# Latent contexts in two jobs with a bank each, in a decoder layer on eight cores

## The chip, the cores and the metric

The kernel runs on all 8 NeuronCores of one Trainium2 chip. Each core works on its own 256 rows of the batch (two tiles of 128 rows) and no core waits for another. The metric is the device time in microseconds of the slowest core; lower is better. On each core five engines work beside each other: TensorE (PE in the profile, its weight loads PEld), VectorE (DVE), ScalarE (ACT), GpSimd (POOL) and SyncE (SP), which here only issues DMAs. They meet through semaphores.

## The reference

All data are float32. The layer is three blocks, each with a residual and a layer norm behind it.

```
x = layernorm(x + attn(x, memory))          # 8 heads, 3 steps of entmax-1.5 attention over 256 memory rows
x = layernorm(x + xattn(x, ctx_512))        # latent attention, 16 heads, softmax over 64 context rows
x = layernorm(x @ (W * scale).T + bias + x) # dense block
```

The change lies in the second block:

```
kv_rope = kv_c * cos + rotate_half(kv_c) * sin
scores  = einsum('bhsr,bhlr->bhsl', q_r, k_r);  attn = softmax(scores)
ctx_c   = einsum('bhsl,bld->bhsd', attn, kv_rope)       # the contexts
ctx_lat = einsum('bhsd,hkd->bhsk', ctx_c, w_kc_kv)
out     = ctx_lat.reshape(b, s, H * K) @ Wo.T
```

The kernel folds `w_kc_kv` and `Wo` into one matrix of output weights, `latent_o`, ahead of time (jobs "b", line 1244), so that a tile's second block ends with contexts, a copy out of the accumulator banks, and one product with `latent_o`.

## The kernel before

The program of each engine is a fixed list, written out by hand in the strings `TURNS`. Each character names a thread, and each time a thread is named, its next stage is issued: `p` is the preparation of weights, `0` to `3` are the attention of two tiles in two halves of heads, `t` and `u` are what follows for tile 0 and tile 1 (output product of the attention, latent attention, dense block, norms), and `f` is a check of convergence. An engine works through its list in order and stands still where a wait isn't met.

For `t` and `u` the stages on PE are: `project` (lines 1076, 1078), `turn_x` (1088), `queries` in two jobs (1098), `scores_lat` (1111), `turn_probs` in two jobs (1120), `contexts` (1133), `project_lat` (1142, 1145), `turn_dense` (1153) and `dense` (1161, 1164). `keep_warm` adds matmuls on idle data ahead of some of them (1023). Every tile has two accumulator banks for this, `LATENT_BANKS`: banks 6 and 7 for `t`, 0 and 1 for `u`.

The 16 heads lie in 8 chunks of two heads: a chunk has 128 partitions, head 0 on partitions 0 to 63 and head 1 on 64 to 127. A chunk takes 128 columns of a bank, so four chunks fill a bank. `probs_t` holds the transposed softmax in this way. Chunks 0 to 3 were moved out of the banks by ACT (line 666) and chunks 4 to 7 by DVE (line 858).

`contexts` is one job of 8 matmuls over 64 array rows, 64 array columns and 256 streamed columns: for each half of the chunks (`side`), for each of the two batch entries of the tile (`b`), and for the two heads of a chunk (`odd`), which lie in the lower or upper 64 array rows. Results of `odd` 0 go to the tile's first bank and those of `odd` 1 to its second; `side` says whether they go to partitions 0 to 63 or 64 to 127. So each bank is complete only when the whole job is, and the heads stand in another order behind it: the host reorders `xwo` and `kckv` by `latent_head`, so that `latent_o` has the same order. Both copies out of the banks, ACT's (line 669, first bank) and DVE's (line 861, second bank), wait for the end of the job. `project_lat` waits for ACT's copy at its first product with `latent_o` and for DVE's at its fifth.

Each matmul of the program stands in the trace as two MATMUL instructions and two weight loads.

## Time and profile before

| | |
|---|---|
| time of three runs, median (lowest to highest) | 170.81 us (170.31 to 172.66) |
| the profiled execution: its own time | 169.78 us |
| its span on the slowest core, core 7 | 168.2 us |
| spans of all cores | 167.0 to 168.2 us |
| PE busy | 138.5 us (82%) |
| DVE busy | 137.8 us (82%) |
| ACT busy | 94.8 us (56%) |
| POOL busy | 18.1 us (11%) |
| granted TensorE clock, mean of core 7 | 0.963 |

The span runs from the first to the last instruction of a core, and the execution's own time is what the device reports for the whole, here 1.6 us more. Busy shares are means over the whole span. The two latent attentions stand at its end, from about 137 us on, so what a change there does is read from that stretch and from what waits there for what.

### The profile page before, as it was taken

The page shows a single profiled execution, that of the slowest core. Times are in us where ns is not written, and L with a number is a line of the kernel's source. Part 1 is how long each engine was busy: PE and PEld are TensorE (multiplying, and loading weights), DVE is VectorE, ACT ScalarE, POOL GpSimd, SP SyncE. Part 2 cuts the span into 40 slices and gives each one's busy share as a digit, 9 for nine tenths or more (in the row PEclk, how much of TensorE's full clock was granted, in tenths as well). Part 3 has the DMA queues.
Part 4 walks back from the last instruction along what each step waited for, and adds up shares of the span by engine and source line. Part 5 has one row for each costly group of instructions (what it writes and reads, how often), then busy time and mean ns, then how long its engine had stood idle before and what let it go on. Part 6 is the DMA issues. An engine that isn't in the chain of part 4 may idle for free.

```text
span 168.2 us, 3370 instructions; the slowest of 8 cores (167.0 to 168.2 us)
## 1 busy us (share of the span) xinstructions
PE 138.5 (82%) x1045; PEld 115.7 (69%) x1045; DVE 137.8 (82%) x595; ACT 94.8 (56%) x222; POOL 18.1 (11%) x63
## 2 busy tenths in 40 slices
PE   6969998802999897888989989897999979969630
PEld 6948885401769676746879879876798958847510
DVE  1623689999999999999999999999987982885350
ACT  3050345583597967798696975797855722322000
POOL 2300000058000010000000000100010120030110
PEclk9999999985599999999999999999999999999997
DMA  3999999930052000700000060000000000000011
GB/s 63 245 281 334 325 293 209 226 136 2 0 168 88 0 0 4 183 4 2 4 0 0 16 238 4 0 0 0 0 4 4 2 0 4 0 0 4 0 39 39
DMA packets 3239, 12.28 MB, mean 73 GB/s; under 512 B 368, under 2 KB 1136, under 8 KB 2288
## 3 DMA queue, kind: packets, MB, share of 16 engines
q1 hardware_dynamic: 3216, 12.00, 25.2%
q8 instruction: 11, 0.18, 0.4%
q14 instruction: 12, 0.10, 0.2%
HBM read 11.74 MB, written 0.26 MB: 71 GB/s over the span
## 4 chain that ended last, share of the span: by engine, by line
DVE 48%; PE 31%; ACT 8%; issue 7%; POOL 1%; DMA 1%; DVEq 0%; ACTq 0%; POOLq 0%
DVE moments L739 17%; DVE top L707 6%; PE banks L1060 5%; DVE resid L731 5%; PE banks L1098 4%; PE banks L1047 3%; ACT resid L630 3%; PE banks L1078 3%; PE banks L1198 2%; PE banks L1038 2%; PE banks L1145 2%; PE banks L1244 2%; PE banks L1023 2%; ACT resid L623 2%; DMA mem<-mem_dram 1%
## 5 line engine op out<-in xcount | busy, mean ns | idle before, releaser
L739 DVE BATCH_NORM_STATS2 moments<-resid 128x6 f32<-128x512 f32 x72 | 48.2, 691 | 1.8 <-ACT resid L623 0.9
L630 ACT ACTIVATE resid<-resid,neg_u 128x256 f32<-128x256 f32 x84 | 36.7, 505 | 13.4 <-DVE neg_u L770 9.7
L1060 PE MATMUL banks<-weights_t,v 128*128 128x128 f32 x192 | 25.1, 279 | 3.0 <-ACT weights_t L639 2.7
L1060 PEld LDWEIGHTS banks<-weights_t,v 128*128 128x128 f32 x192 | 23.0, 191 | 5.1 <-ACT weights_t L639 4.7
L623 ACT ACTIVATE resid<-banks,neg_low 128x256 f32<-128x256 f32 x48 | 19.0, 480 | 8.3 <-DVE neg_low L725 8.3
L707 DVE MAX8 top<-banks 128x8 f32<-128x256 f32 x48 | 17.8, 415 | 1.9 <-PE banks L1038 1.9
L731 DVE TENSOR_SCALAR resid<-resid,neg_u 128x256 f32<-128x256 f32 x60 | 18.0, 345 | 0.1
L1047 PE MATMUL banks<-consts,resid 128*128 128x128 f32 x96 | 14.5, 280 | 3.3 <-DVE resid L731 3.1
L1038 PE MATMUL banks<-k_t,xi_t 128*128 128x256 f32 x64 | 16.2, 387 | 0.6 <-ACT xi_t L643 0.5
L1047 PEld LDWEIGHTS banks<-consts,resid 128*128 128x128 f32 x96 | 10.6, 141 | 7.3 <-DVE resid L731 5.6
L639 ACT ACTIVATE weights_t<-banks 128x512 f32<-128x512 f32 x24 | 13.9, 594 | 2.5 <-PE banks L1047 2.3
L1023 PE MATMUL banks<-idle 128*128 128x128 f32 x70 | 12.0, 337 | 2.4 <-POOL idle L932 1.4
L1023 PEld LDWEIGHTS banks<-idle 128*128 128x128 f32 x70 | 11.1, 246 | 3.2 <-issue 3.1
L1038 PEld LDWEIGHTS banks<-k_t,xi_t 128*128 128x128 f32 x64 | 11.1, 190 | 2.6 <-ACT xi_t L643 1.6
L911 POOL TENSOR_TENSOR span<-top,neg_low 128x4 f32<-128x4 f32 x12 | 2.4, 197 | 87.8 <-DVE neg_low L725 87.8
L643 ACT ACTIVATE xi_t<-banks 128x256 f32<-128x256 f32 x24 | 9.1, 385 | 3.7 <-PE banks L1060 3.7
L1038 PE MATMUL banks<-k_t,q_t 128*128 128x256 f32 x32 | 8.2, 384 | 0.7 <-ACT resid L623 0.7
L1198 PE MATMUL banks<-x_t,wq 128*128 128x256 f32 x32 | 7.6, 381 | 0.5 <-ACT x_t L500 0.5
L1078 PE MATMUL banks<-wo,xi_t 128*128 128x256 f32 x32 | 7.9, 379 | 0.0
L1038 PEld LDWEIGHTS banks<-k_t,q_t 128*128 128x128 f32 x32 | 5.8, 190 | 2.9 <-issue 2.4
L1235 PEld LDWEIGHTS banks<-wk,xwq 128*128 128x128 f32 x64 | 7.6, 192 | 0.1
L1098 PE MATMUL banks<-row_t,latent_q 128*128 128x128 f32 x64 | 7.6, 276 | 0.1
(131 smaller groups left out, 224.6 us busy)
## 6 DMA issues: line engine op xcount, KB each, us to landing
xwo<-xwo_dram SPq DMA_DIRECT2D x2, 1024.0 KB, 10.5
xwq<-xwq_dram SPq DMA_DIRECT2D x2, 1024.0 KB, 15.8
kcq<-kcq_dram SPq DMA_DIRECT2D x2, 768.0 KB, 14.9
wo<-wo_dram SPq DMA_DIRECT2D x1, 1024.0 KB, 13.7
wq<-wq_dram SPq DMA_DIRECT2D x1, 768.0 KB, 8.6
wqr<-wqr_dram SPq DMA_DIRECT2D x1, 768.0 KB, 20.3
wv<-wv_dram SPq DMA_DIRECT2D x1, 512.0 KB, 10.6
kckv<-kckv_dram SPq DMA_DIRECT2D x1, 512.0 KB, 19.0
```

The lines of the kernel that those rows point to most:

```text
L623: ins_ = nc.scalar.activation(by_head(resid0, j)[:, h, :], bank[:, h % 2, :], ACT.Relu, bias=neg_low[:, j, h:h + 1])._wait_ge(w.bound_step ...
L630: ins_ = nc.scalar.activation(by_head(resid, j)[:, h, :], by_head(resid0, j)[:, h, :], ACT.Relu, bias=neg_u[:, j, h:h + 1])._wait_ge(w.sol ...
L639: nc.scalar.activation(weights_t[:, j, 2 * k:2 * k + 2, :], halves(slots[str(n), ("turn", s, 0, k)]), ACT.Square)._wait_ge(w.weights_turne ...
L707: ins_ = nc.vector.max(top[:, j, h, :], bank[:, h % 2, :])._wait_ge(w.scores_ready[n], pair_count(s, k))
L731: ins_ = nc.vector.tensor_scalar(by_head(resid, j)[:, h, :], by_head(resid0, j)[:, h, :], neg_u[:, j, h:h + 1], 0.0, ALU.add, ALU.max)._wa ...
L739: ins_ = nc.vector.bn_stats(moments[:, j, 2 * k:2 * k + 2, :].rearrange("p h m -> p (h m)"), r.rearrange("p h n -> p n h"))._wait_ge(there ...
L1023: matmul(banks[:, bank, 0:P], idle[:, :], idle[:, :], start=True, stop=True)
L1038: ins_ = matmul(halves(bank)[:, h % 2, :], query, k_t[:, h, :], start=True, stop=True)
L1047: ins_ = transpose(quarters(bank)[:, 2 * (h % 2) + t, :], by_head(resid, j)[:, h, P * t:P * (t + 1)], ident)
L1060: ins_ = matmul(quarters(bank)[:, h % 2, :], v[:, t, P * h:P * (h + 1)], weights_t[:, j, h, P * t:P * (t + 1)], start=(t == 0), stop=(t == ...
L1078: ins_ = matmul(banks[:, one, 0:HID], xi_t[:, j, h, :], wo[:, h, :], start=False, stop=(h == HEADS - 1))
L1098: ins_ = matmul(chunks(j)[:, g, :], latent_q[:, t, P * g:P * (g + 1)], row_t[:, j, t, :], start=(t == 0), stop=(t == CT - 1))
```

## The change

`contexts` becomes two jobs, each for four chunks and one bank. Job `q` makes the chunks 4q to 4q+3 and writes them to the tile's bank `q`; within it a head on the lower 64 array rows goes to partitions 0 to 63 and one on the upper 64 rows to partitions 64 to 127, both in the same bank. The copy of bank `q` waits for job `q` alone. `project_lat` becomes two stages, of four products with `latent_o` each. `latent_head` and the reordering on the host go. The list of PE names two more stages for each of `t` and `u`; the other engines' lists stay.

```diff
-              one("scores_lat"), one("turn_probs", 0, 0), one("turn_probs", 0, 1), one("contexts"), one("project_lat"),
-              one("turn_dense"), one("dense")]
+              one("scores_lat"), one("turn_probs", 0, 0), one("turn_probs", 0, 1), one("contexts", 0, 0),
+              one("contexts", 0, 1), one("project_lat", 0, 0), one("project_lat", 0, 1), one("turn_dense"), one("dense")]
...
-           "tut33u33uututfuututuututuuuf",
+           "tut33u33uututfuuttuttuutuutuuuuf",
...
-                            w.lat_made[j], MADE["contexts", 0, 0]).then_inc(w.lat_moved[j], 1)
+                            w.lat_made[j], MADE["contexts", 0, q]).then_inc(w.lat_moved[j], 1)
...
-                        bank_free(one, c, what)
-                        bank_free(two, c, what)
-                        keep_warm(one, c, what)
-                        for side in range(2):
-                            for b in range(2):
-                                at = slice(XD * b, XD * (b + 1))
-                                for odd in range(2):
-                                    head, to = (slice(XD * n, XD * (n + 1)) for n in (odd, side))
-                                    ins_ = matmul(chunks(j)[to, 4 * odd:4 * odd + 4, at], kv_diag[head, j, b, head],
-                                                  probs_t[j][head, 4 * side:4 * side + 4, at], start=True, stop=True)
-                                    if (b, odd) == (0, 0):
-                                        ins_._wait_ge(*lat_there(j, "probs_out", side))
+                        bank_free(LATENT_BANKS[j][q], c, what)
+                        keep_warm(LATENT_BANKS[j][q], c, what)
+                        half = slice(4 * q, 4 * q + 4)
+                        for b in range(2):
+                            at = slice(XD * b, XD * (b + 1))
+                            for odd in range(2):
+                                head = slice(XD * odd, XD * (odd + 1))
+                                ins_ = matmul(chunks(j)[head, half, at], kv_diag[head, j, b, head],
+                                              probs_t[j][head, half, at], start=True, stop=True)
+                                if (b, odd) == (0, 0):
+                                    ins_._wait_ge(*lat_there(j, "probs_out", q))
...
-                        for g in range(CHUNKS):
+                        for g in range(4 * q, 4 * q + 4):
                             ins_ = matmul(banks[:, one, 0:HID], lat_c_t[j][:, g, :], latent_o[:, g, :], start=False,
                                           stop=(g == CHUNKS - 1))
-                            if g % 4 == 0:
-                                ins_._wait_ge(*lat_there(j, "contexts_out", g // 4))
+                            if g == 4 * q:
+                                ins_._wait_ge(*lat_there(j, "contexts_out", q))
```

PE's list around the contexts of `t` before the change (the name `resid` stands for `probs_t` and for the copied contexts, which share its memory; a row's waits are in brackets, `lat_moved` counts what ACT moved and `row_step` what DVE did):

```order
L1098 MATMUL banks<-row_t,latent_q 128x128 x7
L1133 MATMUL banks<-resid,kv_diag 64x4x64 [waits lat_moved0,row_step0]
L1133 MATMUL banks<-resid,kv_diag 64x4x64 x3
L1133 MATMUL banks<-resid,kv_diag 64x4x64 [waits row_step0]
L1133 MATMUL banks<-resid,kv_diag 64x4x64 x3
L1111 MATMUL banks<-kv_diag_t,resid 64x64 [waits lat_moved1,row_step1,prep_emptied_act]
L1111 MATMUL banks<-kv_diag_t,resid 64x64 x15
```

The same place with the change:

```order
L1092 MATMUL banks<-row_t,latent_q 128x128 x7
L1126 MATMUL banks<-resid,kv_diag 64x4x64 [waits lat_moved0]
L1126 MATMUL banks<-resid,kv_diag 64x4x64 x3
L1126 MATMUL banks<-resid,kv_diag 64x4x64 [waits row_step0]
L1126 MATMUL banks<-resid,kv_diag 64x4x64 x3
L1105 MATMUL banks<-kv_diag_t,resid 64x64 [waits lat_moved1,row_step1,prep_emptied_act]
L1105 MATMUL banks<-kv_diag_t,resid 64x64 x15
```

No instruction has another neighbour; the first matmul has lost its wait for DVE, and the semaphore is now raised after the fourth matmul as well as after the eighth. PE's list around the contexts of `u` before:

```order
L1153 MATMUL banks<-consts,off_mean 128x128 [waits row_step0]
L1153 MATMUL banks<-consts,off_mean 128x128
L1133 MATMUL banks<-resid,kv_diag 64x4x64 [waits lat_moved1,row_step1]
L1133 MATMUL banks<-resid,kv_diag 64x4x64 x3
L1133 MATMUL banks<-resid,kv_diag 64x4x64 [waits row_step1]
L1133 MATMUL banks<-resid,kv_diag 64x4x64 x3
L1161 MATMUL banks<-off_mean,consts 128x256 [waits row_step0,ffn_ready]
L1164 MATMUL banks<-ffn_wt,row_t 128x256 [waits lat_moved0]
L1164 MATMUL banks<-ffn_wt,row_t 128x256
L1142 MATMUL banks<-row,consts 128x256 [waits lat_moved1,prep_emptied_act]
L1145 MATMUL banks<-latent_o,resid 128x256 [waits lat_moved1]
L1145 MATMUL banks<-latent_o,resid 128x256 x3
```

And with the change:

```order
L1147 MATMUL banks<-consts,off_mean 128x128 [waits row_step0]
L1147 MATMUL banks<-consts,off_mean 128x128
L1126 MATMUL banks<-resid,kv_diag 64x4x64 [waits lat_moved1]
L1126 MATMUL banks<-resid,kv_diag 64x4x64 x3
L1126 MATMUL banks<-resid,kv_diag 64x4x64 [waits row_step1]
L1126 MATMUL banks<-resid,kv_diag 64x4x64 x3
L1155 MATMUL banks<-off_mean,consts 128x256 [waits row_step0,ffn_ready]
L1158 MATMUL banks<-ffn_wt,row_t 128x256 [waits lat_moved0]
L1158 MATMUL banks<-ffn_wt,row_t 128x256
L1136 MATMUL banks<-row,consts 128x256 [waits lat_moved1,prep_emptied_act]
L1139 MATMUL banks<-latent_o,resid 128x256 [waits lat_moved1]
L1139 MATMUL banks<-latent_o,resid 128x256 x3
```

Here too only the one wait differs. The two halves of `project_lat` stand next to each other, so no other work comes between them. Line numbers of the changed kernel are 6 or 7 lower from here on.

## Rows read from the trace of the kernel before

**Rows 1.** The page: span of the slowest core.
```profile
span 168.2 us, 3370 instructions; the slowest of 8 cores (167.0 to 168.2 us)
```

**Rows 2.** Chain that ended last, 140 us on: start us, us, what was worked on.
```profile
141.70 1.04 PE banks L1133 x16
142.74 1.14 PE banks L1111 x64
...
151.63 1.04 PE banks L1133 x16
...
154.59 3.47 PE banks L1145 x16
```

**Rows 3.** Timeline of PE: start us, us, instruction, count, [idle before <-releaser].
```profile
137.89 3.81 PE L1098 MATMUL banks<-row_t,latent_q 128*128 128x128 f32 x32
...
143.77 0.70 PE L1142 MATMUL banks<-row,consts 128*128 128x256 f32 x2
144.31 3.62 PE L1145 MATMUL banks<-latent_o,resid 128*128 128x256 f32 x16
148.79 1.20 PE L1120 MATMUL banks<-consts,resid 128*128 128x128 f32 x8 [0.86 <-POOL resid L926]
150.50 0.91 PE L1023 MATMUL banks<-idle 128*128 128x128 f32 x6 [0.51 <-DVE off_mean L820]
...
151.56 1.11 PE L1133 MATMUL banks<-resid,kv_diag 64*64 64x256 f32 x16
...
154.43 3.62 PE L1145 MATMUL banks<-latent_o,resid 128*128 128x256 f32 x16
```

**Rows 4.** Timeline of ACT and DVE around the copies of the contexts.
```profile
142.82 0.60 ACT L669 ACTIVATE resid<-banks 128x512 f32<-128x512 f32 x1 [2.28 <-PE banks L1133]
142.82 0.69 DVE L861 COPY resid<-banks 128x512 f32<-128x512 f32 x1 [0.40 <-PE banks L1133]
...
143.97 0.69 DVE L844 TENSOR_REDUCE row_nmax<-banks 128x8 f32<-128x512 f32 x1 [0.46 <-PE banks L1111]
...
145.42 0.72 ACT L662 ACTIVATE resid<-resid,row_rstd 128x512 f32<-128x512 f32 x1 [2.00 <-DVE resid L845]
...
150.52 0.68 DVE L858 COPY resid<-banks 128x512 f32<-128x512 f32 x1
...
151.66 0.38 ACT L672 ACTIVATE row_t<-banks 128x256 f32<-128x256 f32 x1 [1.59 <-PE banks L1153]
...
152.75 0.60 ACT L669 ACTIVATE resid<-banks 128x512 f32<-128x512 f32 x1 [0.70 <-PE banks L1133]
152.75 0.69 DVE L861 COPY resid<-banks 128x512 f32<-128x512 f32 x1 [1.55 <-PE banks L1133]
```

**Rows 5.** Timeline of PE, four windows that end at 141.88, 142.10, 142.32 and 142.60.
```profile
141.63 0.46 PE L1133 MATMUL banks<-resid,kv_diag 64*64 64x256 f32 x4
141.63 0.68 PE L1133 MATMUL banks<-resid,kv_diag 64*64 64x256 f32 x8
141.63 0.89 PE L1133 MATMUL banks<-resid,kv_diag 64*64 64x256 f32 x12
141.63 1.11 PE L1133 MATMUL banks<-resid,kv_diag 64*64 64x256 f32 x16
```

**Rows 6.** Timeline of PE, line 1244, windows that end at 73.40 and 73.60.
```profile
73.17 0.44 PE L1244 MATMUL banks<-xwo,kckv 128*64 128x256 f32 x2
73.17 0.65 PE L1244 MATMUL banks<-xwo,kckv 128*64 128x256 f32 x4
```

**Rows 7.** Timeline of PE, line 1145, windows that end at 144.50 and 144.60.
```profile
144.31 0.38 PE L1145 MATMUL banks<-latent_o,resid 128*128 128x256 f32 x1
144.31 0.59 PE L1145 MATMUL banks<-latent_o,resid 128*128 128x256 f32 x2
```

**Rows 8.** Timeline of PE, windows that end at 142.75 and 142.81.
```profile
142.68 0.29 PE L1111 MATMUL banks<-kv_diag_t,resid 64*64 64x64 f32 x4
142.68 0.34 PE L1111 MATMUL banks<-kv_diag_t,resid 64*64 64x64 f32 x8
```

More of the change, by code:

```diff
@@ L54 @@
 EARLY_BANKS, LATE_BANKS = (4, 5, 6, 7), (6, 7)
-def latent_head(at):
-    chunk, side = at // 2, at % 2
-    return 2 * chunk + 8 * side if chunk < CHUNKS // 2 else 2 * chunk - 7 + 8 * side
 def prep_jobs():
@@ L806, in later @@
                         made = banks[:, LATENT_BANKS[j][s == 2], 0:HID]
-                        dve.wait_ge(w.lat_made[j], MADE[("project", "project_lat", "dense")[s], 0, 3 * (s == 0)])
+                        dve.wait_ge(w.lat_made[j], MADE[("project", "project_lat", "dense")[s], 0, (PAIRS - 1, 1, 0)[s]])
                         if s == 2:
@@ L861, in later @@
                         nc.vector.tensor_copy(lat_c_t[j][:, half, :], chunks(j)[:, half, :])._wait_ge(
-                            w.lat_made[j], MADE["contexts", 0, 0]).then_inc(w.row_step[j], 1)
+                            w.lat_made[j], MADE["contexts", 0, q]).then_inc(w.row_step[j], 1)
                 def prepare(stage, n):
@@ L1124, in later @@
                     elif stage == "contexts":
-                        bank_free(one, c, what)
-                        bank_free(two, c, what)
-                        keep_warm(one, c, what)
-                        for side in range(2):
-                            for b in range(2):
-                                at = slice(XD * b, XD * (b + 1))
-                                for odd in range(2):
-                                    head, to = (slice(XD * n, XD * (n + 1)) for n in (odd, side))
-                                    ins_ = matmul(chunks(j)[to, 4 * odd:4 * odd + 4, at], kv_diag[head, j, b, head],
-                                                  probs_t[j][head, 4 * side:4 * side + 4, at], start=True, stop=True)
-                                    if (b, odd) == (0, 0):
-                                        ins_._wait_ge(*lat_there(j, "probs_out", side))
-                    elif stage == "project_lat":
-                        bank_free(one, c, what)
-                        if plan.fast:
-                            emptied_of(pe, "b", 3)
-                        keep_warm(one, c, what)
-                        matmul(banks[:, one, 0:HID], ident, row[:, j, :], start=True, stop=False)._wait_ge(
-                            *lat_there(j, "scale_row"))
-                        for g in range(CHUNKS):
@@ new lines, in later @@
+                        bank_free(LATENT_BANKS[j][q], c, what)
[9 more added lines that the diff above has]
+                                    ins_._wait_ge(*lat_there(j, "probs_out", q))
+                    elif stage == "project_lat":
+                        if q == 0:
+                            bank_free(one, c, what)
+                            if plan.fast:
+                                emptied_of(pe, "b", 3)
+                            keep_warm(one, c, what)
+                            matmul(banks[:, one, 0:HID], ident, row[:, j, :], start=True, stop=False)._wait_ge(
+                                *lat_there(j, "scale_row"))
+                        for g in range(4 * q, 4 * q + 4):
@@ L1341 @@
     cos, sin = rope_tables()
-    order = [latent_head(at) for at in range(XH)]
     def columns(a):
@@ L1358 @@
         "ffn_w": by_rows(np.asarray(L0_ffn_weight).T),
-        "xwo": np.asarray(L0_xattn_Wo).T.reshape(XH, P, HID)[order].transpose(1, 0, 2),
-        "kckv": np.asarray(L0_xattn_w_kc_kv)[order].transpose(1, 0, 2),
+        "xwo": np.asarray(L0_xattn_Wo).T.reshape(XH, P, HID).transpose(1, 0, 2),
+        "kckv": np.asarray(L0_xattn_w_kc_kv).transpose(1, 0, 2),
         "wqr": np.asarray(L0_xattn_W_qr).reshape(XH, 2, QS, XR).transpose(2, 1, 0, 3),
```

## The prediction

> **What bounds the kernel now.** I read the page first, for the span of 168.2 us [rows 1], and then the chain that ended last, because only work on it can move the end. Both contexts jobs lie on that chain: 1.04 us from 141.70 and 1.04 us from 151.63 [rows 2]. Behind the first stand the latent scores of the other tile, 1.14 us of PE; near the end stands tile u's product with the output weights, 3.47 us [rows 2]. So a longer or shorter contexts job would move the end at once. An earlier copy out of a bank moves it only if PE now stands waiting for that copy.
>
> The next view was the timeline of PE, for idle time ahead of the product with the output weights. It has none: for tile t the identity product starts at 143.77 and the first product with the weights at 144.31, for tile u that one starts at 154.43, and no idle time is noted ahead of any of them [rows 3]. A gap of 0.86 us appears later, ahead of line 1120, which waits for POOL, and one of 0.51 us ahead of the warming matmuls, which wait for DVE [rows 3]. Neither waits for contexts directly.
>
> The third view was the timeline of ACT and DVE. For tile t both copies start at 142.82 and end at 143.42 (ACT) and 143.51 (DVE), while the first product with the weights starts at 144.31, 0.80 us after the later one [rows 3, 4]. For tile u both start at 152.75 and end at 153.35 and 153.44, and the product starts at 154.43, 0.99 us later [rows 3, 4]. The reader should see that the copies are covered on both tiles: by the scores of u on the one, by the dense block of t on the other.
>
> **The change, part by part.** *The copy of the first bank starts earlier.* The fourth matmul, which is the eighth trace instruction, ends 0.68 us after the job's start, at 142.31, and the last 1.11 us after it, at 142.74; ACT's copy began 0.08 us after that [rows 4, 5]. With its own signal it can start at 142.31 + 0.08 = 142.39, which is 0.43 us sooner. For tile u the job starts at 151.56, so the half ends at 152.24 and the copy can start at 152.32; ACT has been free since 151.66 + 0.38 = 152.04 [rows 3, 4]. So it really does start 0.43 us sooner on both tiles. It gains nothing: PE gets to the product no sooner, and ACT's next work for tile u's softmax waits for DVE until 145.42 in any case [rows 4]. DVE's copy still waits for the eighth matmul; behind it, DVE waits 0.46 us for the scores of line 1111 [rows 4]. If the cover went away, DVE's copy, which is not made earlier, would be late next. Term: 0.
>
> *The first matmul loses its wait for DVE.* On tile u that copy (line 858) ended at 150.52 + 0.68 = 151.20, before the job's start at 151.56; on tile t the job follows the queries of line 1098, which end at 141.70 [rows 3, 4]. The wait was already met on both. Term: 0.
>
> *The eight matmuls take other places.* Their number, shape and weight loads stay: 16 instructions of 64 rows, 64 columns and 256 streamed columns. What counts is how many run at a time. In the trace they start in waves of four instructions: 4, 8, 12 and 16 of them have started before 141.88, 142.10, 142.32 and 142.60, and the modelled end moves by 0.22 us a wave [rows 5]. A wave is two matmuls, one on the lower and one on the upper 64 array rows. A matmul of 128 rows and 64 columns goes alone: two instructions, then two more 0.21 us later [rows 6]. One of 128 rows and 128 columns takes 0.21 to 0.22 us per instruction [rows 7]. So it is the two row halves that run beside each other. The change keeps this: of each two matmuls that follow each other, one is on the lower rows and one on the upper. New is that they now write to different partitions of the same bank, where they wrote to the same partitions of two banks. The nearest row is line 1111, whose first two matmuls also go from lower rows to lower partitions and from upper to upper, and start as four instructions in one wave [rows 8]; but they write to two banks. No row has two row halves writing to one bank. Bounds: at best the waves stay as they are, since no row of 64-row matmuls shows more than four in a wave; at worst the two matmuls of a wave go one after the other and the job has eight waves instead of four, 4 x 0.215 = 0.86 us more on each tile. I take 0, by line 1111, which is nearest in shape and placement.
>
> A rule speaks against this choice. The Trainium skill, TensorEngine Tiling (Array Packing), section Gotcha 1: PSUM Pressure, says that different row tiles write to different banks and cannot access the same one simultaneously; by it the second bound would hold, and its cost stands among the rivals. The Trainium skill's page PSUM — Partial Sum Buffer, section PSUM bank collisions raise a hardware error, says that each bank in each partition is a separate RAM; by that the waves would stay. No run so far shows either for this placement.
>
> *Signals and stages.* Each tile raises its semaphore twice more, after the fourth matmul of contexts and after the fourth product with the weights. The wait in the middle of both jobs was there before. To bound the cost of a boundary I use line 1120, where two jobs of four instructions, each with a wait, take 1.20 us, so 0.150 us per instruction against 3.81 / 32 = 0.119 us in line 1098 [rows 3]; (0.150 - 0.119) x 8 = 0.25 us for two starts, or 0.12 us each. Most of that belongs to waits that are there already. I take 0, and 0.25 us per tile (two boundaries of 0.12) as the upper end, 0.5 us in all.
>
> *Order of heads.* The weights for contexts' output arrive in another order on the host, in the same shapes, with the same DMAs. Term: 0. No DMA, no queue of SP or POOL, and no list of ACT or DVE is passed by anything.
>
> **Sum.** The profiled execution took 169.78 us; 169.78 + 0 + 0 + 0 + 0 = 169.8 us. It is 1.03 us below the median of the three runs, 170.81. As I expect no shift, I predict near that median but slightly towards the quicker runs: 170.7 us.
>
> **Rivals.** *The row halves exclude each other on one bank* (slower). The first contexts job ends 0.86 us later; the scores of u follow it on PE without a gap, the softmax of u on DVE waits for them (0.46 us of idle time), the warming matmuls wait for DVE (0.51 us), and so all of it shifts [rows 2 to 4]. The second job is followed by busy PE up to the end of the product with the output weights, which shifts another 0.86 us. Total 1.72 us: 170.81 + 1.72 = 172.5 us. It decides as soon as the second matmul of a pair waits for the first; if only a part of the streams excludes itself, the price is that part. For it: in [rows 5] and [rows 8] the two halves always write to two banks. Against it: they share no partition. 14%. The rule that would make it so is the one of the Trainium skill's page TensorEngine Tiling (Array Packing) named above.
>
> *The copies did gate PE* (faster). If PE was held by ACT's copy in a way that the idle times don't show, the 0.43 us would come back on each tile: 170.81 - 0.86 = 169.95 us. For it: the copies are released by contexts and needed by the product. Against it: 0.80 and 0.99 us of slack, and DVE's copy starts as late as before. 5%.
>
> *The boundaries cost* (slightly slower). Up to 0.5 us: 171.3 us. For it: line 1120. Against it: waves two and three of contexts, between which a wait stood already, are as far apart as the others [rows 5]. 12%.
>
> *The early copy does not come early.* If the signal of the fourth matmul were seen only with the eighth, ACT would start as before; the time is the forecast's. This is counted there.
>
> My forecast, no shift beyond 0.2 us, has 66%, and 3% are left for what I don't see.
>
> **Numbers.** The runs before spread from 170.31 to 172.66 us. The low end is 169.6 us, a little under the profiled execution and under the faster rival. The high end is 172.5 us, which takes in the first rival and the boundaries. What a measurement here can tell from no change is about 2%, 3.4 us. Every case above is inside that: the largest, 1.72 us, is 1.0%. So within 2% gets 0.95, faster 0.02 and slower 0.03, the last two for what I don't see.
>
> **What would show it.** In the profile after, contexts should still be 16 instructions in about 1.1 us per tile, with starts in four waves of 0.22 us; eight waves and about 1.9 us would be the first rival. ACT's copies should start some 0.4 us before DVE's on both tiles. The product with the output weights should start as long after the scores of u as now, with no idle time ahead of it, and still take 3.6 us. A contexts job of 1.1 us with a time more than 1 us off would mean that something outside these stages has moved, and my reading would be wrong in what I left out.

## The result, and the profile after

The changed kernel takes 172.72 us (median of 20 runs, 171.18 to 174.1), the kernel before beside it 170.94 us. In some executions cores show a lower granted clock and take longer, also in the profiled one (core 3 with 0.949 took 172.1 us, core 1 with 0.977 took 169.0), so the ratio leaves such executions out and the profile is read on core 1. The ratio is 1.0085, with a 95% interval from 1.0064 to 1.0106: slower by 0.85%, or 1.45 us of 170.94. I had predicted 170.7 us and no shift, with a range up to 172.5; the time lies 0.2 us above the range.

PE's timeline on core 1 (start us, us, instruction, count):

```profile
141.73 1.73 PE L1126 MATMUL banks<-resid,kv_diag 64*64 64x256 f32 x14
143.09 0.33 PE L1105 MATMUL banks<-kv_diag_t,resid 64*64 64x64 f32 x4
143.29 0.38 PE L1126 MATMUL banks<-resid,kv_diag 64*64 64x256 f32 x2
143.51 1.10 PE L1105 MATMUL banks<-kv_diag_t,resid 64*64 64x64 f32 x60
...
145.07 3.62 PE L1139 MATMUL banks<-latent_o,resid 128*128 128x256 f32 x16
...
152.34 1.94 PE L1126 MATMUL banks<-resid,kv_diag 64*64 64x256 f32 x16
...
156.05 3.62 PE L1139 MATMUL banks<-latent_o,resid 128*128 128x256 f32 x16
```

Line 1126 is contexts, line 1105 the scores, line 1139 the product with the output weights (1133, 1111 and 1145 before). The same 16 instructions that took 1.11 us on either tile [rows 3, 5] now take 1.94 us on tile u. From the start of contexts to the start of the product it is 145.07 - 141.73 = 3.34 us on tile t, where it was 144.31 - 141.63 = 2.68, and 156.05 - 152.34 = 3.71 us on tile u, where it was 154.43 - 151.56 = 2.87 [rows 3, 5]. That is 0.66 + 0.84 = 1.50 us, beside a loss of 1.45 us. Tile t loses 0.18 us less than tile u, for two reasons. Four score instructions of tile u start at 143.09, before the last two of contexts at 143.29, although they stand behind them in the program; the other 60 take 1.10 us, where all 64 took 1.16. And in the kernel before, the scores started 1.05 us after contexts (142.68 - 141.63 [rows 5, 8]) and most likely waited for DVE's copy of u's queries: in e10 and e11 below, with shorter contexts, they start at the same 1.05 us, and there the trace names that copy. The longer contexts first used up that wait; by an estimate from these numbers this is the rest, some 0.12 us.

The same timeline in windows that end at 141.98, 142.20 and 142.42 shows how contexts start:

```profile
141.73 0.43 PE L1126 MATMUL banks<-resid,kv_diag 64*64 64x256 f32 x2
141.73 0.65 PE L1126 MATMUL banks<-resid,kv_diag 64*64 64x256 f32 x4
141.73 0.86 PE L1126 MATMUL banks<-resid,kv_diag 64*64 64x256 f32 x6
```

A wave still takes 0.22 us, but it holds two instructions where [rows 5] has four. So there are eight waves.

The copies of the two banks, first ACT's on both tiles and then DVE's:

```profile
142.86 0.60 ACT L663 ACTIVATE resid<-banks 128x512 f32<-128x512 f32 x1 [2.21 <-PE banks L1126]
153.47 0.60 ACT L663 ACTIVATE resid<-banks 128x512 f32<-128x512 f32 x1 [0.64 <-PE banks L1126]
143.72 0.69 DVE L855 COPY resid<-banks 128x512 f32<-128x512 f32 x1 [1.19 <-PE banks L1126]
154.34 0.69 DVE L855 COPY resid<-banks 128x512 f32<-128x512 f32 x1 [2.35 <-PE banks L1126]
```

ACT's copy does come early, by 0.86 and 0.87 us against DVE's. But it starts 1.13 us after the start of its contexts block on both tiles, where it was 1.19 us before [rows 3 to 5]: what came of it is that DVE's copy is late. The chain of waits that ended last (start us, us, what was worked on) has contexts at 1.88 us on tile u instead of 1.04 [rows 2], and the product after it as long as before:

```profile
152.41 1.88 PE banks L1126 x16
...
156.21 3.47 PE banks L1139 x16
```

### The profile page after: what moved, and what is told of

It is laid out like the page before. It is cut to its first block, busy times and chain, and to the rows that moved or that the text cites. A ratio compares the mean times of both kernels' runs of the same rounds, so it can differ in the third digit from the quotient of the medians.

```text
span 172.1 us, 3370 instructions; the slowest of 8 cores (168.9 to 172.1 us)
## 1 busy us (share of the span) xinstructions
PE 141.1 (82%) x1045; PEld 117.2 (68%) x1045; DVE 138.1 (80%) x595; ACT 95.0 (55%) x222; POOL 18.1 (11%) x63
## 4 chain that ended last, share of the span: by engine, by line
DVE 46%; PE 33%; ACT 7%; issue 7%; DMA 3%; POOL 1%; SPq 0%; DVEq 0%; ACTq 0%; POOLq 0%
DVE moments L733 17%; DVE top L701 6%; PE banks L1054 5%; DVE resid L725 5%; PE banks L1092 4%; ACT resid L624 3%; PE banks L1041 3%; PE banks L1192 3%; DMA x<-x_dram 3%; PE banks L1072 3%; PE banks L1032 2%; PE banks L1126 2%; PE banks L1139 2%; PE banks L1238 2%; PE banks L1017 2%
## 5 line engine op out<-in xcount | busy, mean ns | idle before, releaser
L1017 PE MATMUL banks<-idle 128*128 128x128 f32 x70 | 11.5, 325 | 2.4 <-POOL idle L926 1.4
L1017 PEld LDWEIGHTS banks<-idle 128*128 128x128 f32 x70 | 10.5, 234 | 3.2 <-issue 3.1
L1192 PE MATMUL banks<-x_t,wq 128*128 128x256 f32 x32 | 8.8, 426 | 0.1
L1192 PEld LDWEIGHTS banks<-x_t,wq 128*128 128x128 f32 x32 | 6.9, 218 | 1.9 <-issue 0.8
```

The lines of the kernel that those rows point to most:

```text
L1017: matmul(banks[:, bank, 0:P], idle[:, :], idle[:, :], start=True, stop=True)
L1192: ins_ = matmul(halves(number)[:, h, :], wq[:, i, t, P * h:P * (h + 1)], x_t[:, t, :], start=(t == 0), stop=(t == CT - 1))
```

## The experiments

The question is why eight waves. I write LL for a matmul from the lower array rows (0 to 63) to the lower partitions, LU for lower rows to upper partitions, and so on. Contexts of the kernel before go LL, UL, LL, UL, LU, UU, LU, UU; those of the change LL, UU, LL, UU and the same again. The first runs set three theories against each other: row halves exclude each other on one **bank** (my first rival), matmuls in opposite **corners** exclude each other, or the order of **rows** decides. The last ones brought a fourth, the **quarters**: LL, LU, UL and UU each run their own instructions one at a time, beside the other three. The runs that change contexts, with the length of one block and the number of its instructions for each quarter (where two times stand in place of a ratio, the kernel ran once):

| run | LL, LU, UL, UU | contexts, us | against the kernel before |
|---|---|---|---|
| before | 4, 4, 4, 4 | 1.11 | |
| change, and again in e8 | 8, 0, 0, 8 | 1.94, 1.95 | 1.0085, 1.0084 |
| e1, two banks for each pair | 8, 0, 0, 8 | 1.95 | 1.0104 (1.0078 to 1.0131) |
| e2, one job, one signal | 8, 0, 0, 8 | 1.94 | 1.0104 (1.0078 to 1.013) |
| e3, order of loops | 4, 4, 4, 4 | 1.11 | 172.29 beside 172.45 us |
| e5, two jobs by row halves | 4, 4, 4, 4 | 1.11 | 1.001 (0.9987 to 1.0032) |
| e9, each row half alone | 4, 4, 0, 0, then 0, 0, 4, 4 | 1.08 each | 175.84 beside 172.68 us |
| e10, change in bfloat16 | 4, 0, 0, 4 | 0.64 | 172.13 beside 172.68 us |
| e11, before in bfloat16 | 2, 2, 2, 2 | 0.43 | 171.97 beside 172.68 us |
| e12, corners in turn, bfloat16 | 2, 2, 2, 2 | 0.42 | 171.18 beside 171.29 us |
| e13, each row half alone, bfloat16 | 2, 2, 0, 0, then 0, 0, 2, 2 | 0.41, 0.42 | 172.97 beside 171.29 us |
| e14, the other corners | 4, 4, 4, 4 | 1.11 | 0.9987 (0.995 to 1.0024) |

**e1: two banks.** One job as in the kernel before, with the heads in the change's order; each pair writes to two banks and still goes LL, UU.

```diff
-for side in range(2):
-    for b in range(2):
-        for odd in range(2):
+for odd, side, b in [(odd, odd ^ turn, b) for turn in range(2)
+                     for b in range(2) for odd in range(2)]:
...
-            head, to = (slice(XD * n, XD * (n + 1)) for n in (odd, side))
-            ins_ = matmul(chunks(j)[to, 4 * odd:4 * odd + 4, at], ...
+    ins_ = matmul(chunks(j)[head, 4 * side:4 * side + 4, at], ...
```

> Contexts in one job again, as before the change, but heads and partitions as in the change (lower array rows to partitions 0 to 63, upper to 64 to 127, natural order of heads). Only the order of the eight matmuls differs from the change: the two of a pair go to different banks. Bank theory (two row halves exclude each other only while both write one bank): waves of four instructions, contexts 1.1 us per tile, time as before, 170.9 us, ratio 1.000. Placement theory (they exclude each other whenever they write to different partition halves, whatever the bank): eight waves, 1.9 us per tile, ratio 1.0085 as the change.

Ratio 1.0104. PE's timeline for contexts of tile u:

```profile
154.49 1.95 PE L1126 MATMUL banks<-resid,kv_diag 64*64 64x256 f32 x16
```

The loss is there with two banks for each pair. The bank is not the cause, and my first rival was right on the number of waves only.

**e2: one job, one signal**, in the change's order, so without its signals, its stages and its early copy.

```diff
-one("contexts", 0, 0), one("contexts", 0, 1), one("project_lat", 0, 0), one("project_lat", 0, 1),
+one("contexts"), one("project_lat"),
```

> As e1_two_banks, one job with one signal at its end, but the matmuls in the order of the change: both of a pair to one bank. Bank and placement theories: eight waves, 1.9 us per tile, ratio 1.0085. Theory that the second signal and the split of the stages cost the time: waves of four, 1.1 us per tile, ratio 1.000. If the earlier copy of the first bank in the change is worth anything, this kernel is slower than the change; if nothing, the same 1.0085.

Ratio 1.0104, contexts 1.94 us on tile u. So the second signal and the split stages are not the cause. Here both copies start together (146.77 on tile t), and yet the product starts 3.35 us after contexts on tile t and 3.70 us on tile u, where the change has 3.34 and 3.71: the early copy saves nothing there.

**e3: the order of rows.** The kernel before with its two loops exchanged, so that four matmuls of one row half follow each other.

```diff
-for side in range(2):
+for odd in range(2):
...
-        for odd in range(2):
+        for side in range(2):
```

> The kernel before with the loops of contexts turned: first the four matmuls on the lower 64 array rows, going in turn to partitions 0 to 63 and 64 to 127 of the first bank, then the four on the upper rows. Row theory (only different row halves can run beside each other): neighbours never differ in rows but once, so eight waves and 1.9 us per tile, about 172.4 us. Theory that any two different quarters of the array can run beside each other: 1.1 us per tile, about 170.9 us.

172.29 us beside 172.45; contexts take 1.11 us on both tiles. This order of rows doesn't matter, and the row theory falls. By the quarters, PE doesn't keep to the program's order here: the matmuls of the upper rows stand behind four others and start with them.

**e5: two jobs by row halves.** The change's jobs and signals with the heads of the kernel before; job q takes the matmuls of row half q.

```diff
+head, half = slice(XD * q, XD * (q + 1)), slice(4 * q, 4 * q + 4)
...
+    for side in range(2):
+        to = slice(XD * side, XD * (side + 1))
+        ins_ = matmul(chunks(j)[to, half, at], kv_diag[head, j, b, head],
```

> The change with another division of the same eight matmuls: job q takes the heads on one half of the array rows (lower for the first bank, upper for the second), with the partitions and the order of heads as before the change. The signals, the stages and the earlier copy of the first bank stay as in the change. Corner theory (two 64x64 matmuls run beside each other where they share array rows or array columns, and not where they lie in opposite corners): neighbours share rows, waves of four instructions, contexts 1.1 us per tile; the earlier copy starts 0.43 us sooner and is worth nothing; ratio 1.000. Rival (signals, stages or the bank as such cost): 1.004 to 1.0085, with contexts over 1.1 us.

Ratio 1.001. Contexts and the two copies of tile t:

```profile
144.24 1.11 PE L1132 MATMUL banks<-resid,kv_diag 64*64 64x256 f32 x16
145.37 0.60 ACT L669 ACTIVATE resid<-banks 128x512 f32<-128x512 f32 x1 [2.21 <-PE banks L1132]
145.46 0.69 DVE L861 COPY resid<-banks 128x512 f32<-128x512 f32 x1 [0.42 <-PE banks L1132]
```

The loss is gone, and so is the early copy: ACT's starts 0.09 us before DVE's, not 0.43. The two jobs run beside each other and end together.

**e7: the scores in corners.** The kernel before, with only the order of line 1111 changed: LL, UU eight times, then LU, UL, where it went LL, UU, LU, UL.

```diff
-for g in range(CHUNKS):
-    for odd, b in ((0, 0), (1, 1), (0, 1), (1, 0)):
+for turn, g in ((turn, g) for turn in range(2) for g in range(CHUNKS)):
+    for odd, b in ((0, turn), (1, 1 - turn)):
```

> The kernel before with the 32 matmuls of the latent scores in another order: first all that go from lower rows to lower partitions and from upper to upper in turn, then the other two corners in turn, so that neighbours always lie in opposite corners and go to different banks. Contexts stay. Corner theory: no two run beside each other, the scores take 32 x 0.053 to 0.058 = 1.7 to 1.9 us in place of 1.1 us per tile, ratio 1.008 to 1.011. Theory that opposite corners exclude each other for 256 streamed columns alone, or that the reading of line 1111 in the prediction was right: 1.1 us per tile, ratio 1.000.

Ratio 1.0087 (1.0059 to 1.0116). The first scores job of this run, and then the same in a window that ends at 132.725:

```profile
131.97 1.91 PE L1111 MATMUL banks<-kv_diag_t,resid 64*64 64x64 f32 x64
131.97 0.97 PE L1111 MATMUL banks<-kv_diag_t,resid 64*64 64x64 f32 x25
```

In the kernel before it is

```profile
128.82 1.16 PE L1111 MATMUL banks<-kv_diag_t,resid 64*64 64x64 f32 x64
```

A change of order alone, in another line, makes the same loss. So line 1111 had never shown that pairs in opposite corners fill the array; it had shown all four quarters at work. In this window LL and UU go two by two, 0.058 us a pair, with the other two quarters empty; the first LU starts at 132.733, when 26 of the 32 instructions ahead of it have started. A later instruction for an idle quarter goes ahead only once no more than about six others wait in front of it. So an equal number for each quarter over the whole job, 16 here, isn't enough.

**e8: the change again**, beside e7.

> The change as it is, on the chip and beside the runs of the others of this call, to have its ratio in the same company: 1.0085 to 1.0105, eight waves and 1.9 us of contexts per tile under every theory. The difference to e5_two_jobs_by_rows, which has the same signals and stages, is then the price of the placement alone.

Ratio 1.0084 (1.0059 to 1.0108); contexts take 1.95 us on tile u. e5, with the same signals and stages, has 1.001.

**e4 and e6: a use for the early copy.** If the copy is worth nothing because PE arrives late at the product, then the product of tile u may go ahead of the dense block of tile t: in the kernel before (e4) and in e5 (e6). DVE's and POOL's lists are changed to match; PE's list in e4:

```diff
-"tut33u33uututfuututuututuuuf",
+"tut33u33uututfuututuutuutuuf",
```

> The kernel before, with tile u's product with the output weights placed ahead of the dense block of tile t, and DVE's list changed to match (u's residual before t's last residual; t's last norm behind u's last residual). Nothing in contexts changes. If the tail is bound by PE up to that product: it starts at 153.45 in place of 154.43, once the copies are out, and the end comes 0.6 to 1.0 us sooner, ratio 0.994 to 0.9965. Rival: the copies now gate the product and DVE, which has t's dense block to finish as well, delays u's last residual by as much: ratio 1.000.

> e5_two_jobs_by_rows and e4_tail_swap together: tile u's product with the output weights ahead of the dense block of t, and the first bank copied 0.43 us sooner. In e4_tail_swap the identity product waited 0.94 us for ACT's copy of the first bank. If that wait is all that ate the gain, it shrinks to about 0.5 us and the product starts 0.75 us sooner than in the kernel before against 0.32 us there: ratio 0.996 to 0.9975. Rival (DVE's last norms of both tiles are the bound): ratio 0.999 to 1.000.

Ratios 0.9998 (0.9977 to 1.0019) and 0.9992 (0.9971 to 1.0013); neither gain came. PE's timeline of e4, and SP's output stores in e4 and then in the kernel before:

```profile
153.75 1.11 PE L1133 MATMUL banks<-resid,kv_diag 64*64 64x256 f32 x16
155.79 0.67 PE L1142 MATMUL banks<-row,consts 128*128 128x256 f32 x2 [0.94 <-ACT resid L669]
156.30 3.62 PE L1145 MATMUL banks<-latent_o,resid 128*128 128x256 f32 x16
```

```profile
165.71 1.11 SPq L608 DMA_DIRECT2D out_dram<-out_row  x2
```

```profile
160.41 4.46 SPq L608 DMA_DIRECT2D out_dram<-out_row  x2
```

With its cover gone PE waits 0.94 us, by the trace for ACT's copy, and the product starts 2.55 us after contexts instead of 2.87. Most of these 0.32 us are still there when the second store has been issued, 13.07 us after the start of u's contexts (166.82 - 153.75) instead of 13.31 (164.87 - 151.56). They are lost behind it: the core's span ends 4.1 us later (170.9 us) instead of 3.3 (168.2). Tile t's output now comes out just ahead of tile u's, the two stores being issued within 1.11 us instead of 4.46; that this delays the second one is likely but not shown. In e6 the copy was hardly earlier (the wait is 0.87 us), so this use was not tried with a copy that comes 0.43 us sooner.

**e9: each row half alone.** e5, with the second job made to wait for ACT's copy of the first bank.

```diff
+if (b, side, q) == (0, 0, 1):
+    ins_._wait_ge(*lat_there(j, "contexts_out", 0))
```

> The kernel with two jobs by row halves (1.11 us for the eight matmuls, copies only 0.09 us apart), with one wait more: the first matmul of the second job, which reads the upper array rows, waits for ACT's copy of the first bank. So the four matmuls of the first job, all on the lower rows and to the two column halves in turn, run with nothing beside them; the second job's four as well. Theory (two matmuls run side by side only when they lie on different row halves and the same column half): nothing is side by side in either job, each takes four waves of 0.216 us, about 0.9 us of starts and ends (4 x 0.216), and between the jobs stands the copy, 0.60 us and some 0.1 us at either end. Rival (a pair needs two quarters of the array that are not opposite corners, so the same rows with two column halves do as well): each job takes two waves, about 0.45 us. The end of the kernel: by the theory each contexts block takes 0.9 + 0.8 + 0.9 = 2.6 us instead of 1.11, so some 1.5 us a tile and 3 us in all over the kernel before; by the rival 0.45 + 0.8 + 0.45 = 1.7 us, some 0.6 us a tile and 1.2 us in all. ACT's copy of the first bank should start well before DVE's here by both, some 1.2 to 1.7 us.

175.84 us beside 172.68, 3.16 us more. The first job on tile t:

```profile
143.83 1.08 PE L1132 MATMUL banks<-resid,kv_diag 64*64 64x256 f32 x8
```

Eight instructions, in four waves of two. I read this first as the corner theory had it, each wave one matmul with its two instructions. It can as well be a wave of one instruction of LL and one of LU. The gap inside the wave speaks for that: the second start comes 6 to 7 ns after the first, which by the 3 ns between neighbours in e10 (below) is the third instruction of the job, LU's first.

**e10 and e11: one instruction for a matmul.** In float32 each matmul shows as two instructions, which is what made the waves ambiguous. Both kernels were run with contexts' operands read as bfloat16, where a matmul shows as one.

```diff
+def high(view):
+    pairs = view.bitcast(mybir.dt.bfloat16)
+    return pairs[:, 1::2] if len(view.shape) == 2 else pairs[:, :, 1::2]
...
-matmul(..., kv_diag[head, j, b, head], probs_t[j][head, half, at], ...)
+matmul(..., high(kv_diag[head, j, b, head]), high(probs_t[j][head, half, at]), ...)
```

> The change, with contexts' operands read as the upper 16 bits of each float32 (as bfloat16), so its output is only roughly the reference's. The placement is the change's: each pair in opposite corners of the array. Here each float32 matmul shows as two instructions; the theory to be tested says that the second of them is what takes the opposite corner. By it bfloat16 matmuls, if they show as one instruction each, run side by side in the opposite corners, so the job is as long here as in the kernel before's placement with the same reading (its companion run), within 0.1 us. Rival (opposite corners exclude each other whatever the type): the job here is 1.7 to 2 times as long as its companion's, as 1.94 us is to 1.11 us in float32. Which way the length itself goes from float32 to bfloat16 is not shown by any run so far; both theories need only the two runs against each other. I hold the two as equally likely.

> The kernel before, with contexts' operands read as the upper 16 bits of each float32 (as bfloat16), so its output is only roughly the reference's: the companion of the run of the change with the same reading. Each pair lies on two row halves and the same column half. Both theories: pairs run side by side here, so the eight matmuls take half of eight times one matmul's duration. By the theory that the second instruction of a float32 matmul takes the opposite corner, the companion's job is as long as this one; by the rival it is 1.7 to 2 times as long.

The change's placement, in two windows and whole, and then the placement before, in one window and whole, with the scores of tile u behind it:

```profile
143.77 0.30 PE L1130 MATMUL banks<-resid,kv_diag 64*64 64x256 bf16 x2
143.77 0.42 PE L1130 MATMUL banks<-resid,kv_diag 64*64 64x256 bf16 x4
143.77 0.64 PE L1130 MATMUL banks<-resid,kv_diag 64*64 64x256 bf16 x8
```

```profile
143.89 0.32 PE L1137 MATMUL banks<-resid,kv_diag 64*64 64x256 bf16 x4
143.89 0.43 PE L1137 MATMUL banks<-resid,kv_diag 64*64 64x256 bf16 x8
144.94 1.16 PE L1115 MATMUL banks<-kv_diag_t,resid 64*64 64x64 f32 x64 [0.62 <-DVE resid L843]
```

Four waves of two matmuls against two waves of four; 0.64 us is 1.5 times 0.43, which neither theory had forecast. The number of waves doubles in bfloat16 as well, so the second instruction of a float32 matmul is not the cause. And two matmuls run at once in the change's placement, so the corners need not exclude each other at all. The last row shows one thing more: the scores start 1.05 us after contexts (144.94 - 143.89), as in the kernel before, though contexts are 0.68 us shorter. They wait for line 843, DVE's copy of u's queries (839 before). e10 has the same 1.05 us, with an idle time of 0.41 us.

**e12 and e13: what may run together.** e12 has the kernel before's heads in the order LL, UU, LU, UL, twice. e13 has each row half alone: the first job goes LL, LU, LL, LU and the second UL, UL, UU, UU.

```diff
+for b, odd, side in [(b, odd, odd ^ turn) for b in range(2)
+                     for turn in range(2) for odd in range(2)]:
```

```diff
+for n in range(4):
+    b, side = (n // 2, n % 2) if q == 0 else (n % 2, n // 2)
```

> The kernel before, with contexts' operands read as the upper 16 bits of each float32 (as bfloat16, so the output is only roughly the reference's), and the eight matmuls ordered so that the two row halves always point at opposite partition halves: lower rows to lower, upper to upper, lower to upper, upper to lower, and again. In the two bfloat16 runs before this one a matmul shows as one instruction, and four of them started together in the kernel before's placement, two in the change's. Theory D (what runs at once must write to the same partition half; each row half runs its own matmuls in order, two at a time if they write there as well): the first starts alone, then the pattern shifts by one and pairs with the same destination start together, so the starts come in five waves, of one, two, two, two and one instructions, 0.11 us apart (by the four waves of the change in bfloat16, 0.64 us in all), about 0.75 us in all. Theory E (in bfloat16 opposite corners run side by side; only float32's second instruction took the other corner): four waves of two, 0.64 us in all.

> The kernel with two jobs by row halves and the added wait, so that each job of four matmuls runs with nothing of the other row half beside it, now with the operands read as the upper 16 bits of each float32 (as bfloat16, so the output is only roughly the reference's). The first job, on the lower rows, goes to the two partition halves in turn; the second, on the upper rows, does two matmuls to the lower partitions and then two to the upper. Theory D (what runs at once must write to the same partition half, two at a time on one row half): the first job starts its four one after the other, about 0.11 us apart, the second in two waves of two. Theory E (opposite corners run side by side and the destination does not matter): both jobs look the same, two waves of two if a row half can hold two matmuls, four waves of one if it can't. I hold D as likelier, 70 to 30, as four bfloat16 matmuls started at once in the kernel before's placement, two of them on the same rows and to the same partitions.

e12 in one window and whole, and then the two jobs of e13, each in one window and whole:

```profile
143.30 0.31 PE L1136 MATMUL banks<-resid,kv_diag 64*64 64x256 bf16 x4
143.30 0.42 PE L1136 MATMUL banks<-resid,kv_diag 64*64 64x256 bf16 x8
```

```profile
143.15 0.30 PE L1135 MATMUL banks<-resid,kv_diag 64*64 64x256 bf16 x2
143.15 0.41 PE L1135 MATMUL banks<-resid,kv_diag 64*64 64x256 bf16 x4
144.26 0.31 PE L1135 MATMUL banks<-resid,kv_diag 64*64 64x256 bf16 x2 [0.69 <-ACT resid L673]
144.26 0.42 PE L1135 MATMUL banks<-resid,kv_diag 64*64 64x256 bf16 x4 [0.69 <-ACT resid L673]
```

Both theories missed e12: two waves of four, neither five waves nor four of two. In e13 both jobs run in two waves of two, against the theory of one destination. All four quarters at once in e12, any two of one row half in e13: each quarter simply runs its own. The table follows, with the distance between waves, 0.114 us in e10 (bfloat16) and 0.216 us in float32, times the fullest quarter, and 0.19 to 0.25 us for the first start and the modelled last end, which are read off the same blocks: 4 x 0.216 + 0.25 = 1.11, 8 x 0.216 + 0.22 = 1.95 (1.94 measured), 2 x 0.114 + 0.20 = 0.43, 4 x 0.114 + 0.19 = 0.65 (0.64 measured).

**e14: the other corners.** The decisive run, in float32: the change, with lower and upper partitions exchanged in the second job, so that it goes LU, UL where the change goes LL, UU. Each job still fills one bank, and each pair still lies in opposite corners.

```diff
-head = slice(XD * odd, XD * (odd + 1))
-ins_ = matmul(chunks(j)[head, half, at], kv_diag[head, j, b, head],
+head, to = (slice(XD * n, XD * (n + 1)) for n in (odd, odd ^ q))
+ins_ = matmul(chunks(j)[to, half, at], kv_diag[head, j, b, head],
...
+order = [at if at < XH // 2 else at ^ 1 for at in range(XH)]
```

> The change, with one thing different: in the second job the heads of a pair of rows swap partitions, so that the lower array rows go to the upper partitions and the upper rows to the lower. Both jobs still write one bank each, and the two matmuls of each pair still lie in opposite corners of the array; only the second job's corners are the two that the first leaves empty. Theory Q, formed from the bfloat16 runs (each quarter of the array, given by input rows and output partitions, runs its own instructions one at a time and in order, 0.216 us for one float32 instruction of 256 columns, beside the other three quarters; a few instructions wait ahead of each quarter, so that later ones for another quarter pass them): the four quarters get four instructions each, where the change gives eight to each of two; so four waves of four instructions, 1.11 us a tile, and the four starts of a wave about 0, 7, 27 and 33 ns after its first, because the second job's first two matmuls are the ninth and the eleventh instruction of the block at 3.3 ns each. Time as the kernel before, ratio 0.999 to 1.003. The copies start within 0.1 us of each other, as both banks are finished in the last wave. Rival (opposite corners exclude each other in float32): no pair is side by side, so eight waves, 1.94 us a tile, ratio 1.008 to 1.010. Rival (two row halves can't write to one bank at once): eight waves as well. I hold theory Q at 85%.

Ratio 0.9987 (0.995 to 1.0024). Contexts of tile t whole, the first wave in windows that end at 144.13, 144.15 and 144.17, and the two copies:

```profile
144.12 1.11 PE L1126 MATMUL banks<-resid,kv_diag 64*64 64x256 f32 x16
...
144.12 0.43 PE L1126 MATMUL banks<-resid,kv_diag 64*64 64x256 f32 x2
144.12 0.45 PE L1126 MATMUL banks<-resid,kv_diag 64*64 64x256 f32 x3
144.12 0.46 PE L1126 MATMUL banks<-resid,kv_diag 64*64 64x256 f32 x4
...
145.25 0.60 ACT L663 ACTIVATE resid<-banks 128x512 f32<-128x512 f32 x1 [2.21 <-PE banks L1126]
145.34 0.69 DVE L855 COPY resid<-banks 128x512 f32<-128x512 f32 x1 [0.42 <-PE banks L1126]
```

The loss is gone with the bank, the pairs, the jobs and the signals of the change all in place. Two instructions start by 144.13, the third and the fourth only between 144.13 and 144.17. They come 26 and 33 ns after the first, as was expected for the ninth and the eleventh instruction of the block, the first of LU and of UL (27 and 33). From contexts to the product it is 2.68 us on tile t and 2.87 on tile u, the same as before the change. So the cause is settled: the change gave eight instructions to each of two quarters and none to the other two.

## Why the prediction was wrong, step by step

- **The eight matmuls take other places: the step that failed.** I put 0 for it; it measured 0.66 us on tile t and 0.84 on tile u. I read a wave in [rows 5] as two matmuls on two row halves, and concluded that row halves taking turns was enough. A wave is one instruction from each of four quarters. [Rows 8] fits that as well: the four instructions there are the first of LL, UU, LU and UL. I took them for two whole matmuls, LL and UU, so the nearest row was not near: it had all quarters filled. [Rows 6] I misread in the same way: line 1244 sends its matmuls to the two partition halves in turn, and the second instruction there starts 7 ns after the first, as the first instruction of the next matmul does in contexts. So the row most likely shows two matmuls on two column halves beside each other, not one that goes alone. [Rows 7] was no help. The trace of before had one clue that I didn't use, the gap inside a wave. In windows that end at 141.64, 141.657 and 141.67 its contexts read

```profile
141.63 0.43 PE L1133 MATMUL banks<-resid,kv_diag 64*64 64x256 f32 x2
141.63 0.45 PE L1133 MATMUL banks<-resid,kv_diag 64*64 64x256 f32 x3
141.63 0.46 PE L1133 MATMUL banks<-resid,kv_diag 64*64 64x256 f32 x4
```

  as in e14: the second half of the wave is late, as it would be if it came from far behind in the program.
- **The rule that I weighed.** The Trainium skill, TensorEngine Tiling (Array Packing), section Gotcha 1: PSUM Pressure, was not what decided: e1 pays the loss with two banks, and e14, with two row halves on one bank, has four waves where that section would give eight. Here the measurement decides against it. The same page of the Trainium skill lists, in the section Tile-to-Partition Mapping, four tiles for 64 x 64, one for each pair of input and output halves, and says in Key Properties that tiles run independently. That is what e12 and e14 show, and I had weighed the wrong section of the page.
- **Rival 1 (row halves exclude each other on one bank).** Its waves (eight) and its price of 0.86 us a tile came true on tile u (0.84), its mechanism not; the sign that I had named for it, eight waves, doesn't tell a shared bank from two empty quarters. Its total of 1.72 us was too high, since tile t paid 0.66 instead of 0.86: four scores ran ahead, and before the change the scores had most likely waited for DVE.
- **The early copy: the term of 0 held, its start did not.** I had ACT's copy 0.76 us after the start of contexts (142.39 - 141.63), 0.43 us ahead of DVE's; it came after 1.13 us, 0.86 us ahead of DVE's, and gained nothing. The change with it and e2 without it lose 0.84% (e8) and 1.04%, with overlapping intervals, and their stages are equal within 0.01 us. Rival 2 falls. It is early only because the second bank is late: where all four quarters are filled, both banks end in the last wave (e5, e14).
- **Signals, stages, the wait for DVE, the order of heads: right, at 0.** e14 has the change's signals and stages, its first matmul has lost the wait for DVE, and its heads stand in an order of their own on the host; its ratio is 0.9987. e5 has the signals and stages, with 1.001. The rival of boundaries that cost up to 0.5 us falls: in both, the product starts 2.68 and 2.87 us after contexts, as before.
- **That a longer or shorter contexts job moves the end at once: right for a longer one only.** The longer job costs 1.50 us in the two stages, 1.45 us in the time. A shorter one gains on tile u alone. In e11 contexts are 0.68 us shorter on both tiles; the product of tile u starts 2.19 us after them instead of 2.87, but that of tile t still after 2.68 us, since the scores between wait for DVE's copy of the queries. The chain of [rows 2] goes through contexts there and doesn't show that wait.
- **The range.** It ended at the first rival's time, measured from the median of three runs; the median of 20 of the changed kernel was 0.2 us above that. By the ratio it would have been 1.0085 x 170.81 = 172.3 us, just inside: the edge was a close thing, the step above was not.

## What to carry to other kernels

When matmuls fill only part of the array, count the instructions for each quarter, by input rows and output partitions, and take the fullest quarter as the length; pairs that take turns on the rows say nothing of this. The quarters must also take turns at close range: in e7 each has 16 instructions, but those of LU and UL stand behind all of LL and UU, and the job takes 1.91 us instead of 1.16. Before an instruction type is read from its waves in the trace, ask which instructions of the program the wave holds: a wave of four may be two halves of two matmuls or one of each of four, and the small gaps inside it tell. A copy that starts early is worth something only if someone waits for it, and here it could be early only as long as half of the array stood idle.

## What I had not expected of the hardware

- PE does not keep to the program's order between quarters. In e14 the ninth instruction starts 0.03 us after the first; in the change four score instructions pass the last two of contexts (143.09 against 143.29). In e7 it reached past about six waiting instructions and no further.
- Two jobs with a signal each can end at one time: in e5 and e14 the copies that wait for them start 0.09 us apart.
- Reading the same operands as bfloat16 halves contexts and more (0.43 us against 1.11), and the kernel gains little from it (171.97 beside 172.68 us in one run), since only tile u's block then shortens the path.
